# Softmax division by block transposes, and the last attention with four heads' maxima at once

## What was changed

In all three attentions the division leaves TensorE: VectorE transposes the sums in 32 x 32 blocks, inverts the 16 columns that hold divisors, transposes them back spread over 32 rows, and multiplies. In a1 the sums of the masked-out tiles (which ScalarE accumulates) are brought into the same form by a short fp32 matmul of TensorE ("total" and "carry").

a2 gets a function of its own, attention_quad. Its maxima come from the high halves alone: a unit is one tile of 128 queries and 512 keys for four heads, in 32 rows each of TensorE, into four PSUM banks of which there is one set; VectorE reduces two heads an instruction. 12 such units and one for the last 65 keys make a block. Queries and keys are copied by ScalarE and split by GpSimd (before: both by VectorE), values are copied by ScalarE, scores have two banks instead of three, and each head has its own order of stacked parts, so that its high half lies in its own rows. GpSimd sums 8 of 13 tiles, as it did.

```diff
@@ attention (first attention): order
-            lone[LEAD + 2], lone[LEAD + 3], lone[LEAD + 4] = [(u, n - 1) for u in ("divisors", "spread", "divide")]
+            lone[LEAD + 4] = ("norm", n - 1)
@@ attention: vector
+                elif u[0] == "norm":
+                    n = u[1]
+                    g, o = n // NCH, CH * (n % NCH)
+                    dve.wait_ge(o_taken, NCOPY * (n + 1))
+                    dve.transpose(turned[:, :], dc[:, :]).then_inc(norm_step, 1)
+                    dve.wait_ge(norm_step, 3 * n + 1)
+                    dve.reciprocal(inverse[:, :], turned[:, :].rearrange("p (b r) -> p b r", r=SLOT)[:, :, den_at]).then_inc(norm_step, 1)
+                    dve.wait_ge(norm_step, 3 * n + 2)
+                    dve.transpose(turned[:, :].rearrange("p (b r) -> p b r", r=SLOT), over(inverse[:, :], SLOT)).then_inc(norm_step, 1)
+                    dve.wait_ge(norm_step, 3 * n + 3)
+                    dve.tensor_tensor(ot[:, g, o:o + CH], oc[:, :], turned[:, :], ALU.mult).then_inc(divided, 1)
@@ attention: tensor
-                elif u[0] == "divisors":
-                    for t in range(TPC):
-                        last = pe.matmul(tile_of("m", u)[:, 0, HG * t:HG * t + HG], dc[:, P * t:P * t + P], pick, start=True, stop=True)
-                elif u[0] == "divide":
-                    for t in range(TPC):
-                        last = pe.matmul(tile_of("m", u)[:, 0, P * t:P * t + P], spread[:, t, :, :].rearrange("p j d -> p (j d)"),
-                                         a["ident"][:, :], start=True, stop=True)
...
@@ attention_stacked (now a1 alone): the same division, after
-            work[24:24], work[29:29], work[34:34] = [("divisors", n - 1)], [("invert", n - 1)], [("divide", n - 1)]
+            work[34:34] = [("norm", n - 1)]
+            if passed(n - 1, 0):
+                work[22:22], work[28:28] = [("total", n - 1)], [("carry", n - 1)]
@@ attention_stacked: tensor
+                elif u[0] == "carry":
+                    for j in range(HG):
+                        last = pe.matmul(dst[SLOT * j:SLOT * j + SLOT, :HG * TPC], fold[:, :],
+                                         by_block[:, j, :, :].rearrange("p t u -> p (t u)"), start=True, stop=True)
...
@@ new: attention_quad, order
+    nquad = TPC * nfull + (tail > 0)
+    NST, NQ, NR, NSC = 3, 3, 1, 2
+    LEAD = 4
...
+            for i, u in enumerate(quads(n + 1)):
+                wide.setdefault(nkt * n + i - LEAD if n else i * (nkt - LEAD) // nkt, []).append(u)
+            put(n, nkt, ("turn", n + 1))
+        if n + 2 < NC:
+            put(n, LEAD, ("q", n + 2))
...
+            put(n, LEAD + 4, ("norm", n - 1))
...
+        order += scores[:2] + maxima[:1]
+        order += [("pv", last_n, last_k, 0, parts)] if kept else []
+        order += scores[2:] + lone.get(m, [])
+        order += [("pv", last_n, last_k, 1, parts)] if parts == 2 else []
+        order += [("sum", last_n, last_k)] if weighed else []
...
+        mx = ps("mx", [P, HG, CH])
+        sc = [ps(f"sc{i}", [P, CH]) for i in range(NSC)]
+        po, pd = ps("po", [P, CH]), ps("pd", [P, CH])
@@ attention_quad: gpsimd
+                    pool.tensor_copy(stage[:, i % NST, 0, :w], raw[:, i % NR, :w]).then_inc(high_ready, 1)
+                    pool.wait_ge(high_ready, i + 1)
+                    pool.tensor_tensor(stage[:, i % NST, 1, :w], raw[:, i % NR, :w], stage[:, i % NST, 0, :w],
+                                       ALU.subtract).then_inc(split_ready, 1)
...
+                            pool.tensor_tensor(part_sum[:, :, :], part_sum[:, :, :], tile, ALU.add).then_inc(part_added, 1)
@@ attention_quad: vector
+                if u[0] == "max":
+                    n, i = u[1:]
+                    dve.wait_ge(m_ready, quad_at[u] + 1)
+                    for h in range(0, HG, 2):
+                        if i < TPC * nfull:
+                            dst, src = part_max[:, h:h + 2, i % TPC, i // TPC], mx[:, h:h + 2, :]
+                        else:
+                            dst = part_max[:, h:h + 2, :, nfull]
+                            src = mx[:, h:h + 2, :TPC * tail].rearrange("p j (t k) -> p j t k", t=TPC)
+                        dve.tensor_reduce(dst, src, AX.X, ALU.max).then_inc(m_taken, 1)
...
@@ attention_quad: tensor
+                for t in (i % TPC,) if i < TPC * nfull else range(TPC):
+                    for j in range(HG):
+                        if m and j % 2 == 0:
+                            pe.wait_ge(m_taken, 2 * m - 1 + j // 2)
+                        rows = slice(SLOT * j, SLOT * j + SLOT)
+                        if i < TPC * nfull:
+                            o, w, dst = CH * (i // TPC), CH, mx[:, j, :]
+                        else:
+                            o, w, dst = CH * nfull, tail, mx[:, j, tail * t:tail * t + tail]
+                        last = pe.matmul(dst, qs[rows, j, n % NQ, P * t:P * t + P], ks[rows, g % 2, j, o:o + w], start=True, stop=True)
+                last.then_inc(m_ready, 1)
...
@@ program
-                        attention_stacked(nc, a, p, ws["q"], ws["k"], ws["v"],
+                        later = attention_stacked if n == 0 else attention_quad
+                        later(nc, a, p, ws["q"], ws["k"], ws["v"],
```

More of the change, by code:

```diff
@@ L489, in attention @@
             order.append(("out", n - 1))
-    order += [("divisors", NC - 2), ("spread", NC - 2), ("divide", NC - 2), ("out", NC - 1),
-              ("divisors", NC - 1), ("spread", NC - 1), ("divide", NC - 1)]
+    order += [("norm", NC - 2), ("out", NC - 1), ("norm", NC - 1)]
     by_act = ("k", "q", "s", "turn") + (("v",) if bv is None else ())
-    by_dve = ("pair", "divisors", "divide") + (("v",) if bv is not None else ())
+    by_dve = ("pair",) + (("v",) if bv is not None else ())
     s_at = {u: i for i, u in enumerate(u for u in order if u[0] in by_act)}
@@ L523, in attention @@
         total = sb("total", [P, TPC, HG]) if causal else None
-        inverse = sb("inverse", [P, TPC, HG])
-        spread = sb("spread", [P, TPC, HG, SLOT])
+        inverse = sb("inverse", [P, HG * TPC])
+        turned = sb("turned", [P, CH])
         oc = sb("oc", [P, CH])
@@ L540, in attention @@
         masked, pv_done, sum_done, part_added = sem("masked"), sem("pv_done"), sem("sum_done"), sem("part_added")
-        total_step, inverse_ready, inverse_spread, o_taken = sem("total_step"), sem("inverse_ready"), sem("inverse_spread"), sem("o_taken")
+        norm_step, divided, o_taken = sem("norm_step"), sem("divided"), sem("o_taken")
         block = ctx.enter_context(nc.Block())
@@ L685, in _ @@
                         if kt == 0 and n >= 2:
-                            act.wait_ge(m_taken, m_at[("divisors", n - 2)] + 1)
+                            act.wait_ge(divided, n - 1)
                         c, t = kt // TPC, kt % TPC
@@ L729, in _ @@
                     act.activation(neg_max[:, :], src[:HG * TPC, :P], ACT.Copy, scale=-1.0).then_inc(s_taken, 1)
[L730 to L736, removed]
                 elif u[0] == "out":
@@ L740, in _ @@
                     if n:
-                        act.wait_ge(m_taken, m_at[("divide", n - 1)] + 1)
+                        act.wait_ge(divided, n)
                     act.activation(oc[:, :], po[:, :], ACT.Copy).then_inc(o_taken, 1)
@@ L749, in _ @@
         def _(dve):
-            steps = 0
             for i, u in enumerate(order):
@@ L796, in _ @@
                     last.then_inc(m_taken, 1)
-                elif u[0] == "divide":
-                    g, o = u[1] // NCH, CH * (u[1] % NCH)
-                    dve.wait_ge(o_taken, NCOPY * u[1] + 1)
-                    dve.tensor_tensor(ot[:, g, o:o + CH], oc[:, :], src[:, 0, :], ALU.mult).then_inc(m_taken, 1)
+                elif u[0] == "norm":
[9 more added lines that the diff above has]
+                    dve.tensor_tensor(ot[:, g, o:o + CH], oc[:, :], turned[:, :], ALU.mult).then_inc(divided, 1)
         @block.tensor
@@ L933, in _ @@
                                  a["ident"][:, :]).then_inc(s_ready, 1)
-                elif u[0] == "divisors":
-                    pe.wait_ge(o_taken, NCOPY * (u[1] + 1))
-                    pick = a["ident"][:, :].rearrange("p (j d) -> p j d", d=SLOT)[:, :, den_at]
-                    for t in range(TPC):
-                        last = pe.matmul(tile_of("m", u)[:, 0, HG * t:HG * t + HG], dc[:, P * t:P * t + P], pick, start=True, stop=True)
-                    last.then_inc(m_ready, 1)
-                elif u[0] == "divide":
-                    pe.wait_ge(inverse_spread, u[1] + 1)
-                    for t in range(TPC):
-                        last = pe.matmul(tile_of("m", u)[:, 0, P * t:P * t + P], spread[:, t, :, :].rearrange("p j d -> p (j d)"),
-                                         a["ident"][:, :], start=True, stop=True)
-                    last.then_inc(m_ready, 1)
```

(95 more changed lines are left out.)

437 lines of the change are left out of this document (added).

## What the kernel has to compute

```python
# first attention (head width 16) and, in layer 1, a1 (causal, over the tokens) and a2 (over the context, not causal; width 32)
scores = jnp.einsum('bhqd,bhkd->bhqk', qh, kh) * scale
attn = jax.nn.softmax(scores, axis=-1)
out = jnp.einsum('bhqk,bhkd->bhqd', attn, vh)
...
a = jax.nn.softmax(jnp.einsum('bhsd,bhtd->bhst', q, k) * D ** (-0.5), axis=-1)
if causal:
    s, t = (a.shape[-2], a.shape[-1])
    mask = (jnp.arange(t)[None, :] > jnp.arange(s)[:, None]).astype(a.dtype)
    a = a * mask
o = jnp.einsum('bhst,bhtd->bhsd', a, v)
...
x = x + attention0(layernorm(x), ctx); x = x + ffn0(layernorm(x))
x = x + a1 and a2, each with its own feed-forward part; x = x + routed experts(x)
```

## The kernel as it stood

| | us |
|---|---|
| median of three runs | 3884.2 |
| lowest, highest run | 3876.47, 3910.75 |
| span of the profiled execution (the only time given for it) | 3882.5 |
| TensorE matmul busy | 3392.2 (87%) |
| VectorE busy | 2480.8 (64%) |
| ScalarE busy | 1950.3 (50%) |
| GpSimd busy | 1423.1 (37%) |

### Profiler output for the unedited kernel

How to read it: one execution, slowest core, us unless ns; L and a number is a source line. 1 busy time by engine, 2 the same in 40 slices (tenths; PEclk the granted TensorE clock), 3 DMA queues, 4 the chain that set the end, 5 groups by cost and what they waited for, 6 DMA issues and landing times. The chain is left out here.

```text
span 3882.5 us, 65515 instructions
## 1 busy us (share of the span) xinstructions
PE 3392.2 (87%) x22711; PEld 1574.6 (41%) x22711; DVE 2480.8 (64%) x4757; ACT 1950.3 (50%) x3913; POOL 1423.1 (37%) x719
## 2 busy tenths in 40 slices
PE   5999999725994899999999986899999998969998
PEld 2333333414773233333332264233333232657776
DVE  5877687374114778777787355777777772555665
ACT  2777777421112257566666733255555555423443
POOL 2000000253222241434226140366666666505553
PEclk7999899866997799999999887799999999969999
DMA  1000000177772100100000030100000000437445
GB/s 58 11 15 10 13 6 6 66 271 257 229 241 91 33 13 9 25 6 17 17 9 5 1 107 23 39 14 17 14 15 14 8 9 1 130 112 258 93 83 116
DMA packets 163212, 239.02 MB, mean 62 GB/s; under 512 B 35859, under 2 KB 132826, under 8 KB 155994
## 3 DMA queue, kind: packets, MB, share of 16 engines
q1 hardware_dynamic: 142698, 209.40, 16.9%
q0 software_dynamic: 19056, 24.88, 3.5%
q10 hardware_dynamic: 1152, 0.79, 0.1%
HBM read 136.44 MB, written 68.92 MB: 53 GB/s over the span
## 5 line engine op out<-in xcount | busy, mean ns | idle before, releaser
L1266 DVE TENSOR_REDUCE a_part_max<-a_wb 128x1 f32<-128x512 f32 (+1 forms) x2048 | 1162.0, 625 | 232.3 <-PE a_wb L1338 221.7
L1218 ACT ACTIVATE a_e<-a_sc 128x512 f32<-128x512 f32 (+1 forms) x1472 | 795.2, 599 | 693.2 <-PE a_sc L1372 686.3
L1177 POOL TENSOR_TENSOR a_part_sum<-a_part_sum,a_e 128x2048 f32<-128x2048 f32 x160 | 724.6, 4528 | 103.3 <-ACT a_e L1218 87.1
L1338 PE MATMUL a_wb<-a_ks,a_qs 96*128 96x512 f16 (+1 forms) x2048 | 738.9, 372 | 26.5 <-DVEq L1246 9.5
L1372 PE MATMUL a_sc<-a_qs,a_ks 97*128 97x512 f16 (+1 forms) x1472 | 545.7, 384 | 11.7 <-DMA a_qs<-a_neg_max 8.1
L757 DVE TENSOR_REDUCE xa_part_max<-xa_mx 128x2 f32<-128x802 f32 x512 | 471.4, 986 | 128.1 <-PE xa_mx L864 125.4
L693 ACT ACTIVATE xa_e<-xa_sc 128x512 f32<-128x512 f32 (+1 forms) x832 | 445.6, 597 | 130.2 <-PE xa_sc L851 122.7
L1338 PEld LDWEIGHTS a_wb<-a_ks,a_qs 96*128 96x128 f16 x2048 | 200.6, 98 | 620.6 <-DVE a_part_max L1266 451.6
L1395 PE MATMUL a_po<-a_e,a_v 128*32 128x512 f32 (+1 forms) x2432 | 324.0, 605 | 1.9 <-ACT a_dc L1189 1.0
L1166 POOL TENSOR_TENSOR a_em<-a_e,a_later 128x512 f32<-128x512 f32 x64 | 80.9, 1265 | 579.1 <-issue 365.8
L887 PE MATMUL xa_po<-xa_e,xa_v 128*32 128x256 f32 (+1 forms) x3328 | 269.5, 396 | 7.5 <-ACT xa_oc L743 2.6
(11 more groups left out here) (362 smaller groups left out, 4589.5 us busy)
## 6 DMA issues: line engine op xcount, KB each, us to landing
experts_w_up<-in_we SPq DMA_DIRECT2D x32, 1024.0 KB, 6.5
wall<-expert_halves SPq DMA_DIRECT2D x18, 1088.0 KB, 7.1
experts_w_down<-in_we SPq DMA_DIRECT2D x32, 512.0 KB, 6.0
a_qs<-a_stage SPq DMA_DIRECT2D x360, 32.0 KB, 1.9
moe_xr<-sorted_rows SPq DMA_DIRECT2D x79, 136.5 KB, 2.1
a_ks<-a_stage SPq DMA_DIRECT2D x336, 32.0 KB, 1.9
choose_whole<-in_wm SPq DMA_DIRECT2D x18, 544.0 KB, 9.0
expert_halves<-choose_cut SPq DMA_DIRECT2D x18, 544.0 KB, 8.3
```

The source lines that it names most:

```text
L1177: pool.tensor_tensor(part_sum[:, :, :], part_sum[:, :, :], tile, ALU.add).then_inc(pool_added, 1)
L1218: act.activation(e[:r, m % ering, j, :], sc[(HG * m + j) % NSC][:r, :], ACT.Exp, scale=scale).then_inc(exp_done, 1)
L1266: dve.tensor_reduce(part_max[:, j, t, k:k + 1], src[:, :mxw], AX.X, ALU.max).then_inc(unit_taken, 1)
L1338: last = pe.matmul(dst[:, :mxw], qs[:STACK, j, n % NQ, P * t:P * t + P], ks[:STACK, g % 2, j, mxs[k]:mxs[k] + mxw], start=True, stop=True)
```

## On the chip

The edit saved 0.8% of the run time.

The changed kernel takes 3854.2 us (median of 10 runs, 3846.2 to 3861.6) against 3882.1 us before in the same comparison: ratio 0.992, 95% interval 0.990 to 0.994, 28 us less. The prediction was 3715 us with a range of 3645 to 3795. The profiled execution took 3848.14 us, its span is 3846.3 us.

A forecast was written before the change was run, and what follows sets the result against it. In the last attention GpSimd (about 40 us) and VectorE (about 41) were to bound blocks at 41 to 42 us. Last, first and causal attention: 3884 - 125 - 25 - 20 = about 3714 us; predicted 3715, range 3645 to 3795.

The forecast's parts named there:

- the new division: Causal attention (a1): a little less gain than the first attention, 20 us, since the carried sums add matmuls.
- the price of a maxima matmul: a2: 0.33 us each, 20.9 us a block; four heads at once should save some 14 us a block.
- the division (2.5 forecast): a2: taking the division's matmuls off TensorE saves about 2.5 us a block more.
- what the new order costs TensorE: a2: TensorE could go near 35 us a block; the forecast names no cost of a new order.
- GpSimd, forecast at about 40 us a block: a2: additions and a copy about 34 us a block; splitting and a handover gap bring it to about 40.
- VectorE's loop through the single set of banks: a2: 33 to 34 us of work, but units wait for matmuls and back: about 41 us a block.
- The prediction's 1.2 us for a reduction: a2: a two-head VectorE reduction of 1024 takes about 1.2 us; 24 of them a block.
- VectorE's part of the division: Priced in the first attention: VectorE takes on about 1.2 us a block.
- way to a slower kernel: Single banks and GpSimd's sums block TensorE, clock drops, transposes delay maxima: block 53 us, 3950 us; over 1% slower 0.03.
- the division's matmuls were on the path: First attention: they cost 2.4 us a block on a full TensorE; about 1.6 stays, 25 us less.
- a2's later start: a2: a slower first block gives back 5 to 10 us of the 130 saved.

## Review

### Why the prediction was wrong

**Main cause.** The kernel gained 28 us instead of some 170, for two reasons. In the last attention (a2) TensorE set the length of nearly every block before the change and sets it still. The maxima taken from it were worth 8.1 us a block, not 14, and other parts of the change took most of that back: 51.1 us a block became 47.8, and with a first block that came 12.9 us later a2 gave 38 us instead of 125. And in the causal attention (a1) the new division, forecast to save 20 us, cost 33: with the old division put back there alone, a1 took 852.7 us from first to last block instead of 885.9.

**The first step that failed in a2: the price of a maxima matmul.** The prediction divided the group's busy time by its count, 250.2 us for 766, 0.33 us each, 20.9 us a block. That busy time is a union of lengths from start to modelled end, and each length overlaps the next instruction. Leaving half of the old maxima out gave 0.17 to 0.18 us for each. By the starts of the matmuls all 64 took 12.9 us a block, and the new units of four heads take 4.8. So the saving was 8.1 us, and 2.1 more for the division (2.5 forecast).

**The second step: what the new order costs TensorE was put at nothing.** By starts, scores went from 12.7 to 15.6 us a block, value sums from 13.0 to 14.3, idle time from 1.1 to 3.2, projections by 0.6: 6.9 us in all. The trace shows two causes. One is the changing shape of the array. Behind a score the next matmul starts after 0.22 us where it uses the same shape (another score, or an old maxima unit of 96 rows), but after 0.31 to 0.32 us where it is a four-head unit of 32 rows, and 0.31 us where it is a value sum. The old order mixed scores and maxima of like shape; the new one changes shape after every pair of scores, 65 changes a block instead of 40. The Trainium skill says in "TensorEngine Tiling (Array Packing)", Key Properties, that "Changing tiling mode (not just tile) drains the TensorE"; the trace agrees, with 0.09 to 0.10 us for such a change here. At that price the 25 more changes make some 2.4 us of the 6.9, an estimate. The other cause is waiting: projections now take a score bank, and there are two of these instead of three, so a projection starts 0.85 us behind a score, 0.63 us later than a score does. No run took the two apart.

**The other bounds in a2.** GpSimd, forecast at about 40 us a block, was not the bound: with half of each addition left out, seven of a2's 15 blocks kept their length to 0.1 us. The other eight, shorter by 1.7 to 5.6 us, are just those in which the clock had fallen: in six of them VectorE's multiply had waited for an addition (2.07 us instead of 0.69) and TensorE had stopped for 1.44 us, and in the last TensorE stood waiting (2.11 us, through ScalarE) for one of GpSimd's sums. Without all this a2 took 22.6 us less. VectorE's loop through the single set of banks did not set the pace either, by the waits alone: TensorE lacked a free bank for 17.1 us in 600 us. The prediction's 1.2 us for a reduction (1220 ns measured) was right, but it was spent on an engine that did not set the pace.

**The step that failed in a1: VectorE's part of the division.** The prediction priced it at about 1.2 us more a block, from instructions that meet nothing, and let it cost TensorE no waiting. In three blocks of a1 the division met GpSimd's additions of 4.53 us: an addition of 128x16 took up to 3.40 us instead of 0.18, the multiply 4.08 instead of 0.69, and TensorE, with only three banks of maxima ahead of VectorE, stood for 7.6 to 7.9 us. With the division moved ahead of GpSimd's additions, nothing else changed, both were short again and a1 took 27.7 us less. The old multiply read one input from PSUM and took 687 ns whether GpSimd was adding or not. The Trainium skill states this in "SBUF — State Buffer", Who interferes with whom: "A DVE instruction with two SBUF inputs contends with a GpSimd instruction that reads SBUF"; the later one waits for the other's end. This case's trace agrees; the transposes and the reciprocal, with one input, kept their 0.70 to 0.71 and 0.25 us beside the same additions. In other blocks the chain of VectorE's division stopped TensorE for 1.35 us with no addition near. The prediction had delays by the transposes as its way to a slower kernel, but not this price.

**The clock.** Over 1300 to 2200 us the mean granted clock was 0.99 before and 0.96 after. The stops of 1.35 us and more that VectorE's division brought to a1 were each followed by a stretch at the lower clock; stops of 1.07 us, which both kernels have in a1, were not. In the second block of a group the stop was 1.35 us, the stretch at 0.50 lasted 10.2 us, and the block took 58.7 us instead of 54.7. So a stop on a full TensorE could cost more than its length.

**What held, and luck in it.** In the first attention the division's matmuls were on the path, and GpSimd adds nothing up there: 26.5 us less in 15 blocks, 25 forecast. That the sum came out so near is luck in part. Blocks without a fall of the clock became 2.1 us shorter, not 1.6 (41.7 to 39.6, 38.3 to 36.2), the last one 4.9. In the last block but one the division's chain stopped TensorE for 1.39 us, the clock then stood at 0.50 for 20.5 us, and the block took 41.9 us instead of 34.5. Each kernel's profiled execution also had one fall of the clock there behind no stop over 0.3 us, which made a block 9.9 us longer before and 8.3 us after; its cause stays open. a2's later start, forecast at 5 to 10 us, was 12.9.

### What to carry to other kernels

Price an instruction on a full, pipelined engine by the time to the next start, or by leaving some of them out, not by the busy time of its group; and count the changes of array shape that a new order brings. Before work goes to VectorE beside a busy GpSimd, look at where both inputs lie: an instruction with two SBUF inputs can wait for the end of whatever GpSimd is reading, so keep one input in PSUM or put it where GpSimd rests. On an engine that sets the pace, a stop can cost its length and then some, through the clock.

### What the runs showed of the hardware beyond the forecast

A VectorE addition of 128x16 elements took 0.18 us where GpSimd did nothing and 3.40 us where it met one of GpSimd's additions. A change of the array's shape between two matmuls cost 0.09 to 0.10 us of start-to-start time. And a stop of TensorE of 1.35 us was followed by 10.2 us at half clock in some blocks and by 3.4 us in others.
